# Four key buffers, page loads spread over the units, and the end of the attention laid out anew, in a fused four-layer kernel on one core

## The chip, the cores and the metric

One core of one Trainium2 chip runs the whole program. The metric is the device time of one execution in microseconds (us). The engines are TensorE (PE in the rows), VectorE (DVE), ScalarE (ACT), GpSimd (POOL) and SyncE (SP), which here only issues transfers. Each engine works through its own instructions in order and waits on semaphores.

## The reference, cut to what matters

```python
# x: 32 sequences of 32 tokens, 512 features
x = x + einsum('bsi,boi->bso', x, w0[adapter])            # layer 0
x = x + attention(x)                                      # layer 1
x = x + einsum('bct,bcd->bdt', x, w2[subject])            # layer 2
x = x + (x @ W.T + 2 * gated low-rank experts)            # layer 3

# attention: 32 query heads, 8 key/value heads of 128, scale 1/sqrt(128)
q, k, v = x @ Wq.T, x @ Wk.T, x @ Wv.T
q, k = rope(rmsnorm(q)), rope(rmsnorm(k))
k_all = concat(k_cache[pages[b]], k)    # 16 pages of 32 keys, and 32 new keys
v_all = concat(v_cache[pages[b]], v)
scores = where(valid, q @ k_all * scale, -1e30)
o = softmax(scores) @ v_all
out = o @ Wo.T
```

## The kernel before, in words

All is float32. A product that must be exact is split: each factor into a high part (rounded) and a low part (the rest), and TensorE does high x high, high x low and low x high. ScalarE writes high parts, VectorE low parts.

Stage A does layer 0 and the projections. The projections are cut in units of 128 tokens by 512 output columns: 80 for q and k (each normalised, turned by its position, transposed and stored to `qk_scratch`), then 16 for v (copied into one half of `square` by ScalarE and stored to `v_scratch`, line 461). `units(i)` holds eight units. SP stands in the middle of all of it: it fetches the next weights (`load_w`, line 365), stores units (line 391), and in `units(4)` also loads the cached keys of sequences 0 and 1, 16 pages each in one go (`load_pages`, line 377). GpSimd gathers the first values there (line 575).

Stage B is the attention. A pair is one sequence with one key/value head: 256 pairs, 32 to a tile of four sequences, eight pairs to a sequence. Each engine runs the same slots n = 0..31 per tile t. In slot n TensorE computes the scores of pair n (line 938), transposes the probabilities of pair n-2 (948), and multiplies those of pair n-3 by the values (970). VectorE adds the mask and takes the row's minimum (1257) and writes the low part of the keys of pair n+2 (1225). ScalarE copies the transposed probabilities (793), writes the high part of the keys of pair n+3 (750), and does exp, which also sums each row into `total` (807). In slots 3 and 4 of a sequence ScalarE splits q of the next one (760). GpSimd copies the probabilities of the new columns (625) and gathers values (575). `kt` holds the keys of two sequences. SP loads sequence b when the keys of b-2 are split (`s_klo`), and in its queue stand behind the 16 page numbers and pages the store of o of b-2 (477) and the new values of b (454).

Stage C multiplies o by Wo, one query head after another. o is not yet divided by the sums of exp. When the last pair is done, TensorE transposes `total` (line 1009), VectorE inverts it (1279), SP writes it to `inv_scratch` and loads it back broadcast over partitions (`inv_b`, line 501, 2 MB for each key/value head), beside o of that head (`o_raw`, 506) and its rows of Wo (498). GpSimd then divides each of the four query heads of a group (648), ScalarE writes high parts of o and Wo (826, 828), VectorE low parts (1287, 1291), and TensorE does 24 matmuls a head (1017). Groups alternate between two buffers (c = 0, 1). The weights of layers 2 and 3 are loaded by SP after the first two groups (535 to 549). Layers 2 and 3 follow.

## Time and profile before

| | |
|---|---|
| median of 3 runs | 1293.2 us (1292.87 to 1303.51) |
| the profiled execution: time / span | 1299.2 / 1297.4 us |
| stage A | 0 to 396 us |
| stage B | 396 to 1018 us |
| stage C | 1037 to 1240 us |
| layers 2 and 3 | 1240 to 1297 us |
| TensorE / VectorE / ScalarE / GpSimd busy | 91 / 65 / 63 / 50% of the span |

The profile is of one execution. An engine's idle time before an instruction is put down to what released it. Shares of the whole span mix the stages, so a stage is read from its own stretch.

### The profile page before, as it was taken

The page shows a single profiled execution, that of the slowest core. Times are in us where ns is not written, and L with a number is a line of the kernel's source. Part 1 is how long each engine was busy: PE and PEld are TensorE (multiplying, and loading weights), DVE is VectorE, ACT ScalarE, POOL GpSimd, SP SyncE. Part 2 cuts the span into 40 slices and gives each one's busy share as a digit, 9 for nine tenths or more (in the row PEclk, how much of TensorE's full clock was granted, in tenths as well). Part 3 has the DMA queues.
Part 4 walks back from the last instruction along what each step waited for, and adds up shares of the span by engine and source line. Part 5 has one row for each costly group of instructions (what it writes and reads, how often), then busy time and mean ns, then how long its engine had stood idle before and what let it go on. Part 6 is the DMA issues. An engine that isn't in the chain of part 4 may idle for free.

```text
span 1297.4 us, 27560 instructions
## 1 busy us (share of the span) xinstructions
PE 1177.1 (91%) x7914; PEld 1011.7 (78%) x7914; DVE 843.6 (65%) x1812; ACT 812.6 (63%) x1823; POOL 651.7 (50%) x630
## 2 busy tenths in 40 slices
PE   2899997899989999999998999999999496999998
PEld 1467775688878999899898999989899375777773
DVE  6568885698715777677776777767677363465552
ACT  2267676588827888788887878878788321222210
POOL 0356689888701555555564564545553343364300
PEclk9899999899999999999999999999999797999999
DMA  8999666755363898788898888898889559558101
GB/s 343 411 403 363 227 187 216 242 178 178 114 154 103 290 314 282 263 289 271 299 307 266 280 294 259 276 306 276 273 301 284 194 203 324 163 181 254 51 1 65
DMA packets 223261, 314.05 MB, mean 242 GB/s; under 512 B 20420, under 2 KB 184772, under 8 KB 214084
## 3 DMA queue, kind: packets, MB, share of 16 engines
q1 hardware_dynamic: 201826, 245.18, 56.6%
q0 software_dynamic: 20480, 67.13, 15.8%
q10 hardware_dynamic: 866, 0.79, 0.2%
q8 instruction: 27, 0.44, 0.1%
q14 instruction: 62, 0.51, 0.1%
HBM read 266.75 MB, written 46.27 MB: 241 GB/s over the span
## 4 chain that ended last, share of the span: by engine, by line
PE 47%; SPq 19%; issue 13%; DMA 8%; DVE 6%; POOL 3%; ACT 2%; DVEq 1%; ACTq 0%; POOLq 0%
PE proj_ps L875 13%; PE acc L1017 8%; SPq L377 8%; PE o_ps L970 8%; PE s_ps L938 6%; SPq L371 5%; PE pt_ps L948 3%; DMA kt<-kcache 3%; DMA w_sb<-w 2%; PE acc L1055 2%; PE turn_ps L887 2%; PE l_ps L863 2%; DVE wo_lo L1291 2%; DVE k_lo L1225 2%; POOL straight L585 1%
## 5 line engine op out<-in xcount | busy, mean ns | idle before, releaser
L575 POOL DMA_INDIRECT vt<-vcache,v_now x256 | 281.9, 1101 | 68.1 <-issue 56.5
L970 PE MATMUL o_ps<-probs_t,vt 128*128 128x128 f32 x2048 | 276.3, 279 | 10.1 <-DVE o_sb L1248 7.0
L1257 DVE CUSTOM_DVE_ANT_0 probs<-s_ps,mask 128x544 f32<-128x544 f32 x256 | 184.1, 719 | 128.4 <-issue 127.9
L970 PEld LDWEIGHTS o_ps<-probs_t,vt 128*128 128x128 f32 x2048 | 252.9, 194 | 14.4 <-issue 14.4
L1225 DVE TENSOR_TENSOR k_lo<-kt,k_hi 128x544 fp32r<-128x544 f32 x256 | 184.7, 722 | 31.2 <-ACT k_hi L750 31.2
L750 ACT ACTIVATE k_hi<-kt 128x544 fp32r<-128x544 f32 x256 | 166.7, 652 | 42.9 <-DMA kt<-kcache 42.6
L793 ACT ACTIVATE probs_t<-pt_ps 128x512 f32<-128x512 f32 x256 | 151.3, 591 | 64.0 <-PE pt_ps L948 61.9
L807 ACT ACTIVATE probs<-probs,low 128x544 f32<-128x544 f32 x256 | 189.6, 741 | 0.0
L625 POOL TENSOR_TENSOR new_p<-probs,small 128x128 f32<-128x128 f32 x64 | 36.8, 576 | 279.0 <-ACT probs L807 279.0
L938 PE MATMUL s_ps<-k_hi,q_hi 128*128 128x288 f32 (+1 forms) x512 | 171.4, 335 | 2.3 <-DVE low L1257 2.3
L948 PE MATMUL pt_ps<-const,probs 128*128 128x128 f32 x1024 | 155.7, 275 | 12.5 <-ACT probs L807 12.5
L875 PE MATMUL proj_ps<-w_hi,x1t_hi 128*128 128x512 f32 x384 | 160.0, 417 | 6.0 <-ACT square L781 3.3
L585 POOL TENSOR_TENSOR straight<-straight,crossed 128x512 f32<-128x512 f32 x80 | 113.9, 1424 | 92.9 <-DVE sumsq L1192 92.3
L875 PE MATMUL proj_ps<-w_hi,x1t_lo 128*128 128x512 f32 x384 | 151.9, 396 | 0.0
L875 PE MATMUL proj_ps<-w_lo,x1t_hi 128*128 128x512 f32 x384 | 151.4, 394 | 0.0
L938 PE MATMUL s_ps<-k_lo,q_hi 128*128 128x288 f32 (+1 forms) x512 | 148.4, 290 | 0.0
L938 PE MATMUL s_ps<-k_hi,q_lo 128*128 128x288 f32 (+1 forms) x512 | 148.4, 290 | 0.0
L648 POOL TENSOR_TENSOR o_raw<-o_raw,inv_b 128x1024 f32<-128x1024 f32 x32 | 91.4, 2885 | 111.2 <-DMA inv_b<-inv_scratch 97.1
L1017 PE MATMUL acc<-wo_hi,o_hi 128*128 128x512 f32 x256 | 102.7, 401 | 40.5 <-DVE wo_lo L1291 40.5
L826 ACT ACTIVATE o_hi<-o_raw 128x1024 fp32r<-128x1024 f32 x32 | 33.9, 1059 | 163.9 <-PE acc L1017 132.8
L948 PEld LDWEIGHTS pt_ps<-const,probs 128*128 128x128 f32 x1024 | 118.9, 141 | 14.1 <-ACT probs L807 14.1
L1287 DVE TENSOR_TENSOR o_lo<-o_raw,o_hi 128x1024 fp32r<-128x1024 f32 x32 | 58.6, 1831 | 106.5 <-ACT wo_hi L828 106.4
(112 smaller groups left out, 2197.1 us busy)
## 6 DMA issues: line engine op xcount, KB each, us to landing
kt<-kcache SPq DMA_DIRECT2D x512, 128.0 KB
w_sb<-w SPq DMA_DIRECT2D x33, 1024.0 KB, 11.4
w_raw<-wqkv SPq DMA_DIRECT2D x22, 1024.0 KB, 7.8
qk_scratch<-staged SPq DMA_DIRECT2D x80, 256.0 KB, 3.7
q_raw<-qk_scratch SPq DMA_DIRECT2D x32, 512.0 KB, 4.5
inv_b<-inv_scratch SPq DMA_DIRECT2D x8, 2048.0 KB, 15.9
o_scratch<-o_sb SPq DMA_DIRECT2D x31, 512.0 KB
o_raw<-o_scratch SPq DMA_DIRECT2D x7, 2048.0 KB, 11.6
```

The costliest lines, as they stand in the source:

```text
L575: pool.indirect_dma_start(vt[:, k, j], None, vcache.rearrange("r (f n) -> (r f) n", f=HALVES), bass.IndirectOffsetOnAxis(ap=v_now[:, c, f ...
L585: pool.tensor_tensor(straight[:, r], straight[:, r], crossed[:, c], ALU.add)\
L750: act.activation(k_hi[:, r].rearrange("d (a b) -> d a b", b=PSIZE), kt[:, c, :, hk * PSIZE:(hk + 1) * PSIZE], ACT.Copy).then_inc(s_khi, 1)
L793: act.activation(probs_t[:, n % 2], pt_ps[n % 2][:, :], ACT.Copy).then_inc(s_ptc, 1)
L807: act.activation(mine, mine, ACT.Exp, bias=low[:, n % 4:n % 4 + 1], scale=-1.0, accum_out=total[:, bass.ds(n % HK * NB + TB * t + n // HK, ...
L875: last = pe.matmul(proj_ps[n % 2][:, :], a[:, k, xs], w[:, c, k], start=(k == 0 and w is w_hi and a is x1t_hi), stop=(k == KC - 1 and a is ...
L938: last = pe.matmul(scores_ps[:, lo:hi], q[:, c, hk * P:(hk + 1) * P], k[:, r, lo:hi], start=(q is q_hi and k is k_hi), stop=(q is q_lo))
L948: last = pe.transpose(pt_ps[n % 2][:, j * P:(j + 1) * P], probs[:, n % (2 * PER), j * P:(j + 1) * P], ident)
L970: last = pe.matmul(o_ps[:, h, 0:P], vt[:, f, j, h * D:(h + 1) * D], probs_t[:, n % 2, j * P:(j + 1) * P], start=(j == 0), stop=False)
L1017: last = pe.matmul(acc[t][:, :], a[:, n % 2, t * P:(t + 1) * P], w[:, n % 2], start=(first and a is o_hi and w is wo_hi), stop=(last_head ...
L1225: dve.tensor_tensor(k_lo[:, r].rearrange("d (a b) -> d a b", b=PSIZE), kt[:, c, :, hk * PSIZE:(hk + 1) * PSIZE], k_hi[:, r].bitcast(F32).r ...
L1257: dve.tensor_tensor_reduce(probs[:, n % (2 * PER)], scores_ps, mask[:, n // HK % 2], -SCALE, 3e38, ALU.add, ALU.min, low[:, n % 4:n % 4 + 1])\
```

## The change

What it does:

- `kt` becomes four buffers (`K_KEPT`). SP loads the pages of sequence b+2 at the place where it loaded those of b, and q of b+1 behind the new values of b. The pages of sequences 0 and 1 are asked for two at a time, after each unit of `units(4)` and of `units(9)`; those of 2 and 3 right after stage A, before the first tile.
- The values projected in stage A go round four buffers (`V_RING`), two of them in `table`, which is not needed any more.
- The sums of all but the last two sequences (`NORMED` = 30) are transposed in slot 18 of the last tile and inverted in slot 19. Those of sequences 30 and 31 (`LATE` = 2) are inverted pair by pair on VectorE, and GpSimd multiplies the probabilities of each such pair before TensorE transposes them (`normalise`).
- While it does that for sequence 31, GpSimd also divides the first group of heads in halves of 15 sequences. VectorE copies o of the first head group of sequences 30 and 31 straight into `o_raw`.
- In stage C only 30 of 32 sequences are divided; the inverses are asked for when the group's divisions are done, and the second pair of groups stands ahead of the weights of layers 2 and 3.
- Stage C's tiles are laid out anew in memory, and the last tile is written out after the loop on TensorE and SP.

```diff
+V_RING = 4
+K_KEPT = 4
+LATE = 2
+NORMED = NB - LATE
+        LAST = PAIRS - TP
+        FIRST_LATE = TP - LATE * HK
+        TURN_TOTALS = FIRST_LATE + 2
...
-                    if isinstance(i, int) and i == GROUP_ITERS - 1 and n % GT == 2:
-                        load_pages(n // GT, n // GT)
+                    if isinstance(i, int) and i >= GROUP_ITERS - 1:
+                        b = 0 if i == GROUP_ITERS - 1 else 1
+                        load_pages(b, b, n * (NPP // BODY), NPP // BODY)
...
+            sp.wait_ge(s_qlo, 2)
+            load_q(2, 0)
+            for b in range(2, K_KEPT):
+                load_new_k(b, b)
+                load_pages(b, b)
...
                     sp.wait_ge(s_klo, HK * (b - 1))
-                    load_pages(b, c, with_new=True)
+                    if not isinstance(t, int) or b + 2 < NB:
+                        load_pages(b + 2, (m + 2) % K_KEPT)
+                        load_new_k(b + 2, (m + 2) % K_KEPT)
                     store_o(b - 2, c)
...
                     sp.wait_ge(s_pvn, HALVES * (b - 1))
                     load_new_v(b, c)
+                    if not isinstance(t, int) or b + 1 < NB:
+                        load_q(b + 1, 1 - c)
...
+            def load_pair(i):
+                for c in range(2):
+                    sp.wait_ge(s_onorm, HEADS * (i - 1) + G * (c + 1))
+                    load_inverse(2 * i + c, c)
+                    sp.wait_ge(s_olo, HEADS * (i - 1) + G * (c + 1))
+                    load_wo(2 * i + c, c)
+                    load_heads(2 * i + c, c)
+
+            load_pair(1)
...
+            def normalise(n):
+                x = n - FIRST_LATE
+                pool.wait_ge(s_inv_late, x + 1)
+                pool.tensor_tensor(probs[:, n % (2 * PER)], probs[:, n % (2 * PER)],
+                                   inverse_late[:, x:x + 1].to_broadcast([P, KEYS]), ALU.mult)\
+                    .then_inc(s_norm, 1)
...
             def turn_probs(p, n):
-                pe.wait_ge(s_exp, p + 1)
+                if isinstance(p, int) and p >= LAST + FIRST_LATE:
+                    pe.wait_ge(s_norm, p - LAST - FIRST_LATE + 1)
+                else:
+                    pe.wait_ge(s_exp, p + 1)
+                if isinstance(p, int) and p == LAST + TURN_TOTALS - 1:
+                    pe.wait_ge(s_inv, 1)
...
-                if n >= 2:
-                    act.wait_ge(s_vstored[n % 2], 16 * TB * (n // 2))
+                if n >= V_RING:
+                    act.wait_ge(s_vstored[n % V_RING], 16 * TB * (n // V_RING))
```

SP, from the new values of the first two sequences to the q of sequence 3. Before, the block of sequence 2 stands there and waits for the keys of sequence 0 (`s_klo`):

```order
L454 DMA vn<-v_scratch 128x2x128 [waits s_vstored1,s_vstored0]
...
L371 TENSOR_LOAD pages_all [waits s_klo]
L371 ISA x32
L383 DMA q_raw<-qk_scratch 128x1024
L384 DMA kt<-qk_scratch 128x256
...
L477 DMA o_scratch<-o_sb 128x1024 [waits s_o]
L454 DMA vn<-v_scratch 128x2x128 [waits s_pvn]
```

After (each TENSOR_LOAD stands before 16 page transfers, of which none is shown):

```order
L473 DMA vn<-v_scratch 128x2x128 [waits s_vstored2,s_vstored3,s_vstored1,s_vstored0]
...
L398 DMA q_raw<-qk_scratch 128x1024 [waits s_qlo]
L402 DMA kt23<-qk_scratch 128x256
L389 TENSOR_LOAD pages_all
...
L402 DMA kt01<-qk_scratch 128x256
L502 DMA o_scratch<-o_sb 128x1024 [waits s_o]
L473 DMA vn<-v_scratch 128x2x128 [waits s_pvn,s_qlo]
L398 DMA q_raw<-qk_scratch 128x1024
```

Three blocks of pages (sequences 2, 3 and 4) now stand between the q of sequence 2 and that of sequence 3.

GpSimd, from the gathers behind slot 15 of the last tile to the first division of the second group. Before:

```order
L575 DMA vt<-vcache,v_now 128x512 x4
L625 TENSOR_TENSOR new_p<-probs,small 128x128 [waits s_exp,s_nt] x3
L648 TENSOR_TENSOR o_raw<-o_raw,inv_b 128x32x32 [waits s_oin0]
L648 TENSOR_TENSOR o_raw<-o_raw,inv_b 128x32x32 x3
L648 TENSOR_TENSOR o_raw<-o_raw,inv_b 128x32x32 [waits s_oin1]
```

After:

```order
L615 DMA vt<-vcache,v_now 128x512 x4
L688 TENSOR_TENSOR probs<-probs,inverse_late 128x544 [waits s_inv_late] x2
L615 DMA vt<-vcache,v_now 128x512 [waits s_pv,s_rows]
...
L667 TENSOR_TENSOR new_p<-probs,small 128x128 [waits s_exp,s_norm,s_nt]
L688 TENSOR_TENSOR probs<-probs,inverse_late 128x544 [waits s_inv_late]
L681 TENSOR_TENSOR o_raw<-o_raw,inv_b 128x15x32 [waits s_oin0]
L688 TENSOR_TENSOR probs<-probs,inverse_late 128x544 [waits s_inv_late]
L681 TENSOR_TENSOR o_raw<-o_raw,inv_b 128x15x32
...
L681 TENSOR_TENSOR o_raw<-o_raw,inv_b 128x30x32 [waits s_oin1]
```

Sixteen multiplications of 544 columns and eight half heads have come into the last two sequences; the gathers of the last group stand singly between them.

SP, from the second group's loads of stage C on. Before:

```order
L498 DMA wo_raw1<-wo 128x2048
L506 DMA o_raw1<-o_scratch 128x32x128
L501 DMA inv_b1<-inv_scratch 128x4096
L535 DMA w3_sb<-w3 128x2048
...
L549 DMA w2_sb<-w2 32x32
...
L498 ISA [waits s_olo]
L498 DMA wo_raw0<-wo 128x2048
```

After:

```order
L514 DMA o_raw1<-o_scratch 128x32x128 [waits s_ostored1,s_ostored0]
L509 DMA inv_b1<-inv_scratch 128x3840
L559 DMA o_scratch<-o_sb 128x512 [waits s_o]
L509 DMA inv_b0<-inv_scratch 128x3840 [waits s_onorm,s_ostored1]
L506 DMA wo_raw0<-wo 128x2048 [waits s_olo]
L514 DMA o_raw0<-o_scratch 128x32x128
L509 DMA inv_b1<-inv_scratch 128x3840 [waits s_onorm]
L506 DMA wo_raw1<-wo 128x2048 [waits s_olo]
...
L579 DMA w3_sb<-w3 128x2048
```

The third and fourth group's loads have moved ahead of the weights of layers 2 and 3.

## Rows read from the trace of the kernel before

**Rows 1.** Two stretches: PE, PEld, DVE, ACT, POOL busy; clock; DMA share; GB/s.

```profile
396.00:978.00 582.00, 557.14 (x4830) 536.38 (x4829) 421.18 (x1111) 481.31 (x1079) 308.47 (x321) 0.98 0.84 276
1037.00:1240.00 203.00, 181.89 (x770) 146.34 (x771) 107.44 (x71) 47.36 (x60) 82.84 (x29) 0.96 0.58 189
```

**Rows 2.** VectorE's timeline: first pair of sequences 0, 1, 18, 19, 30 (start, length).

```profile
396.98 0.72 DVE L1257 CUSTOM_DVE_ANT_0 probs<-s_ps,mask 128x544 f32<-128x544 f32 x1 [9.10 <-issue]
413.86 0.72 DVE L1257 CUSTOM_DVE_ANT_0 probs<-s_ps,mask 128x544 f32<-128x544 f32 x1 [0.71 <-issue]
743.48 0.72 DVE L1257 CUSTOM_DVE_ANT_0 probs<-s_ps,mask 128x544 f32<-128x544 f32 x1 [0.74 <-issue]
761.61 0.72 DVE L1257 CUSTOM_DVE_ANT_0 probs<-s_ps,mask 128x544 f32<-128x544 f32 x1 [0.70 <-issue]
977.84 0.72 DVE L1257 CUSTOM_DVE_ANT_0 probs<-s_ps,mask 128x544 f32<-128x544 f32 x1 [0.74 <-issue]
```

**Rows 3.** Waits from 400 to 1010: total us, times, longest.

```profile
ACT k_hi L750 <- DMA kt<-kcache: 42.6, 21, 4.4
SPq L371 <- DVE k_lo L1225: 50.3, 18, 7.3
```

**Rows 4.** Chain that ended last, stretches from 406 and 735 (start, length, what).

```profile
408.28 0.98 SPq L371
...
753.16 5.51 issue
773.44 4.87 DMA kt<-kcache
```

**Rows 5.** SP's timeline at the start of the attention.

```profile
400.01 0.92 SPq L454 DMA_DIRECT2D vn<-v_scratch  x2
423.39 0.43 SPq L477 DMA_DIRECT2D o_scratch<-o_sb  x1
```

**Rows 6.** Busy times and clock behind a long wait, columns as in rows 1.

```profile
778.00:790.00 12.00, 9.50 (x67) 9.25 (x67) 6.97 (x19) 9.53 (x22) 4.54 (x6) 0.86 0.78 240
```

**Rows 7.** TensorE's timeline before the heads, and among them.

```profile
1037.04 0.77 PE L1017 MATMUL acc<-wo_hi,o_hi 128*128 128x512 f32 x1 [19.39 <-DVE wo_lo L1291]
1097.61 0.80 PE L1017 MATMUL acc<-wo_hi,o_hi 128*128 128x512 f32 x1 [11.73 <-DVE wo_lo L1291]
```

**Rows 8.** SP's and ScalarE's timeline around the first pages.

```profile
225.10 8.19 SPq L377 DMA_DIRECT2D kt<-kcache  x16
234.14 0.33 SPq L365 DMA_DIRECT2D w_raw<-wqkv  x1
243.07 0.63 ACT L681 ACTIVATE w_hi<-w_raw 128x512 fp32r<-128x512 f32 x1 [4.42 <-DMA w_raw<-wqkv]
```

**Rows 9.** ScalarE's and TensorE's timeline in the value units.

```profile
360.69 0.60 ACT L781 ACTIVATE square<-proj_ps 128x512 f32<-128x512 f32 x1 [4.18 <-DMA v_scratch<-square]
361.35 0.79 PE L875 MATMUL proj_ps<-w_hi,x1t_hi 128*128 128x512 f32 x1 [3.34 <-ACT square L781]
```

**Rows 10.** Transfers of q_raw, from issue to landing.

```profile
DMA to landing us min/median/max: 3.6/4.5/5.6
```

**Rows 11.** ScalarE's timeline: the split of the next q.

```profile
751.93 0.62 ACT L760 ACTIVATE q_hi<-q_raw 128x512 fp32r<-128x512 f32 x1
```

**Rows 12.** Instructions on o_raw and straight (ns min/median/max).

```profile
L648 POOL TENSOR_TENSOR o_raw<-o_raw,inv_b x32: 2318/2838/3387, 1028.5 to 1213.5; 128x1024 f32<-128x1024 f32 x32
L1287 DVE TENSOR_TENSOR o_lo<-o_raw,o_hi x32: 1224/1336/3402, 1032.4 to 1230.4; 128x1024 fp32r<-128x1024 f32 x32
L585 POOL TENSOR_TENSOR straight<-straight,crossed x80: 1272/1298/1770, 39.8 to 348.5; 128x512 f32<-128x512 f32 x80
```

**Rows 13.** The page's groups: the gathers (busy us, mean ns, idle before).

```profile
L575 POOL DMA_INDIRECT vt<-vcache,v_now x256 | 281.9, 1101 | 68.1 <-issue 56.5
```

**Rows 14.** Chain that ended last: the last four heads.

```profile
1217.49 22.06 PE acc L1017 x96
```

**Rows 15.** TensorE's waits from 1017 to 1240.

```profile
PE acc L1017 <- DVE wo_lo L1291: 40.5, 13, 19.4
```

More of the change, by code:

```diff
@@ L265, in build @@
         s_meansq = sem("s_meansq")
-        s_vstored = [sem(f"s_vstored{i}") for i in range(2)]
+        s_vstored = [sem(f"s_vstored{i}") for i in range(V_RING)]
         s_qkw = sem("s_qkw")
@@ L292, in build @@
         s_q = [sem(f"s_q{i}") for i in range(2)]
-        s_k = [sem(f"s_k{i}") for i in range(2)]
+        s_k = [sem(f"s_k{i}") for i in range(K_KEPT)]
         s_vnew = [sem(f"s_vnew{i}") for i in range(2)]
@@ L639, in _ @@
                 tile(t)
-            tile(NT - 1)
+            for x in range(TP // PER):
+                if x * PER < FIRST_LATE:
+                    new_columns(NT - 1, x)
+                else:
+                    late_group(x)
             def head(i, n):
@@ L996, in slot @@
                         new_values((n - 3) % TP // PER, arrived)
+                if isinstance(t, int) and t == NT - 1 and n == TURN_TOTALS:
+                    for f in range(HALVES):
+                        last = pe.transpose(pt_ps[1][:, f * P:(f + 1) * P], total[:, f * P:(f + 1) * P], ident)
+                    last.then_inc(s_totals, 1)
             pe.wait_ge(s_blank, 1)
@@ L1000, in _ @@
                 slot(0, n, True, n >= 2, n >= 3)
-            with pe.Fori(1, NT) as t:
+            with pe.Fori(1, NT - 1) as t:
                 for n in range(TP):
                     slot(t, n, True, True, True)
+            for n in range(TP):
+                slot(NT - 1, n, True, True, True)
             for n in range(3):
                 slot(NT, n, False, n < 2, True)
-                if n == 1:
-                    pe.wait_ge(s_ptc, PAIRS - 1)
-                    for f in range(HALVES):
-                        last = pe.transpose(pt_ps[0][:, f * P:(f + 1) * P], total[:, f * P:(f + 1) * P], ident)
-                    last.then_inc(s_totals, 1)
             def head(i, n, first, last_head):
@@ L1015, in head @@
                 for t in range(NT):
+                    if first and t == NT - PER:
+                        pe.wait_ge(s_o, GROUPS)
                     for a, w in ((o_hi, wo_hi), (o_hi, wo_lo), (o_lo, wo_hi)):
@@ L1258, in slot @@
                        .then_inc(s_low, 1)
+                if late and do_pair and n > FIRST_LATE:
+                    invert(n - 1 - FIRST_LATE)
                 if do_split:
```

211 lines of the change are left out of this document (130 added, 81 removed).

## The prediction

> **What bounds the kernel now.** I read the stages first. In the long attention stage TensorE is busy 557 of 582 us [rows 1], so what can be won there is waiting, not work. The starts of the sequences say how much. VectorE begins the first pair of sequences 0 and 1 at 396.98 and 413.86, of sequences 18 and 19 at 743.48 and 761.61, of sequence 30 at 977.84 [rows 2]. Sequence 18 takes 18.13 us: that is TensorE's own pace, since it is busy in nearly all of it. From sequence 1 to sequence 30 it is 29 sequences in 564.0 us, 19.45 each, so 564.0 - 29 x 18.13 = 38.2 us are lost. The waits name the thief: ScalarE sits before the key split for pages, 42.6 us in 21 waits [rows 3].
>
> Why the pages come late is in SP's queue. One sequence's page block runs from 408.28 to 423.39: 16 page numbers read into registers, then q, the new keys and 16 page transfers, 15.1 us [rows 4, 5]; store and new values follow, so 16.1. Once in four sequences comes 5.51 us at the loop's end [rows 4]. The last page lands 4.87 us after its issue [rows 4]. With two buffers a block starts when the keys of two sequences ago are split: 15.1 + 4.9 = 20.0 us after that against 18.13, and 25.5 at the loop's end. On average SP needs 16.1 + 5.5/4 = 17.5 us per sequence. That is under 18.13, so it is latency, not capacity; SP itself waited 50.3 us for the split [rows 3].
>
> Long waits cost twice: around 784 the granted clock is 0.86 of the upper level of 2.4 GHz, after TensorE had stood idle [rows 6].
>
> Behind the attention TensorE stands 19.39 us, until 1037.04, and later 11.73 us, until 1097.61 [rows 7].
>
> **The change part by part.**
>
> 1. The pages of sequence 0, in one go before. SP issues 16 from 225.10 on, and only at 234.14 can it fetch the next weights; ScalarE waits 4.42 us for them until 243.07 [rows 8]. Now two pages follow each unit. I take 4.5 us, the wait; 0 if GpSimd's backlog of gathers sets that stretch anyway, 6 with the slow clock behind it.
>
> 2. The ring of four value buffers. ScalarE waits 4.18 us for stored values, and TensorE 3.34 until 361.35 [rows 9]; the slow clock behind it and a smaller second wait bring this to about 5.7. But sequence 1's pages now stand on SP's queue in the last units before, about 2.4 us of them behind the last q/k store, which makes the first value stores late. I take 4.7, bounds 2 to 5.7.
>
> 3. The four key buffers. Pages are asked for two sequences (36 us) before use. All of the loss may go: 38.2. The other end is 0 (SP or the transfers become the bound, a rival below). I take 38.2, since SP's 17.5 fit in 18.13.
>
> 4. What the new order does to q at the start. SP is done with the first new values 400.93 - 396.98 = 3.9 us after sequence 0's first pair [rows 5, 2]. Then q of sequence 2 (0.4) and three blocks of new keys and pages (sequences 2, 3, 4), each 15.1 - 0.4 = 14.7, so 44.1; a store and new values (1.0), and only then q of sequence 3, issued at 49.5 and landed 4.5 later [rows 10] at 54. ScalarE splits that q 751.93 - 743.48 = 8.45 us after the first pair of the sequence before [rows 11, 2]. Sequence 2 starts 16.88 + 18.13 = 35.0 after sequence 0, so it wants q at 43.5. It waits 10.5 us with exp, transposed copies and key splits behind it, and TensorE with them. I take -11, with the slow clock and less the pipeline's slack. Bounds: -5 if blocks go faster with nothing to wait for, -16 if the transfers crowd. From then on SP gains 0.6 us a sequence; q of sequence 4 lands at about 69 and is wanted at about 72.
>
> 5. The last two sequences. GpSimd now multiplies each of 16 probability tiles by its inverse before TensorE may transpose it. This operation is not in the trace. GpSimd takes 1.30 for 512 columns and at least 2.32 for 1024 [rows 12], so 1.4 for 544 and 1.25 for the half head of 480. Let u be the start of sequence 30. GpSimd first has its four gathers, (281.9 + 68.1)/256 = 1.37 each [rows 13], and is free at u + 5.7. The eight tiles of sequence 30: 8 x 1.4, 4 gathers 5.5, two copies of new columns 1.0, sum 17.7. To the last tile of sequence 31: 8 x 1.4, 7 half heads 8.75, a copy 0.5, sum 20.5. The two engines also block each other: VectorE's subtraction o_lo takes 1.22 us alone and up to 3.40 beside GpSimd's division, which itself has a median of 2.84 against 2.32 [rows 12]. The key subtractions have the same form, so I add 2.4 and 3.0 us. Last tile: u + 49.3, some 10.6 us behind the natural u + 38.7. Then a half head and the new columns (1.7), their transpose and copy (0.7), the first head's high parts on ScalarE (1.7) and low parts on VectorE (1.9) and 0.2 between: first head matmul at u + 55.5. Before it is 1037.04 - 977.84 = u + 59.2. So the 19.39 us gap closes, but most of it goes into a slower attention end: +3.7. Bounds -6 (inverses land late, below) to +9 (no collisions).
>
> The Trainium skill bears on this: its page SBUF — State Buffer, section Who interferes with whom, says that a VectorE instruction with two SBUF inputs and a GpSimd instruction that reads SBUF exclude each other for the whole instruction. The o_lo rows agree, and it speaks against putting this work on GpSimd. Without it the sum would be 5.4 us better, with it as it stands.
>
> The one 1.8 us inversion and its wait in pair 17's transposes hide behind GpSimd's lateness. Were GpSimd in time, they would cost TensorE about 1.
>
> 6. The heads. Each is 22.06/4 = 5.51 us of TensorE [rows 14], 32 of them 176.4; the stage takes from 1037.04 to 1239.55, 202.5. Of TensorE's 40.5 us of waits here [rows 15], 19.39 lie before the stage, 11.73 go (the inverses and heads of the second pair are asked for ahead of the 32 small w2 loads, not behind them), and 9.4 stay: about 1.3 a group, the same collision of divisions with low parts. The w2 loads now stand before the third pair, for which I add 2. After: 176.4 + 9.4 + 2 = 187.8, a gain of 14.7. Bounds 8 to 20.
>
> **Sum.** 4.5 + 4.7 + 38.2 - 11 + 3.7 + 14.7 = 54.8 us. The profiled execution took 1299.2 (span 1297.4), and so 1244.4 after. It stands 6 us over the median of 1293.2; the same share, 0.9578, gives 1239 for the median.
>
> **The rivals.**
>
> A. SP or the transfers bind the attention. For it: transfers are busy 0.84 of the stage [rows 1], 0.90 at the new pace, and SP has only 0.6 us to spare a sequence. With page issues 0.06 us slower the pitch is 18.6 and 31 sequences lose 15: 1254. Against: SP waited for the split, not the reverse [rows 3].
>
> B. The other side, slower than before: the same mechanism, stronger. It decides at a pitch p at which the other terms, 54.8 - 38.2 = 16.6, are eaten: 19.45 + 16.6/31 = 20.0, when SP needs 2.5 us more per sequence than now, and each page issue 0.16 more. At 20.6 it costs 31 x 0.6 = 19: 1312. No row shows such an issue rate over a whole block.
>
> C. The inverses land late. GpSimd's first half head waits for the inverses, which cannot be asked for before pair 19, about u + 12; TensorE's transposes wait behind it. GpSimd gets there at about u + 27. A landing within 8 us (u + 20) is free; one of 16 to 22, as for later heads, stops everything for up to 7 and cools the clock: 9 us more, 1248.
>
> D. The costs I added are hidden: the divisions hardly collide and q of sequence 3 is 5 us less late: 1239 - 11 = 1228.
>
> E. The prefetch does not work as it says, some other wait takes the pages' place each sequence, and term 3 gives a third: 1239 + 25 = 1264.
>
> **How the numbers follow.** Forecast 0.50 (1232 to 1246), A 0.12, B 0.03, C 0.15, D 0.15, E 0.05. A difference under 1%, 13 us, is what a measurement of this kernel can't tell from none. The range takes in A, C and D and the bounds of terms 4 and 5, and leaves out B and E: 1222 to 1260. Faster by over 1% means under 1280: all but B and some of E's worse sisters, 0.94; within 1% 0.03; slower 0.03.
>
> **What would show it.** The first pairs of sequences lie 18.1 apart from sequence 4 on, and ScalarE's waits for pages are gone. One wait of about 10 us stands before the q split of sequence 3. In the last 16 pairs the pitch is about 2.9 us, and TensorE waits for GpSimd there. TensorE's first head matmul comes 3 us after its last attention matmul and 55 after the start of sequence 30. No wait of 11 us among the heads. It is wrong if the pitch stays over 18.6, if TensorE waits over 20 us in the last two sequences, or if the third pair of heads waits for its data.

## The result, and the profile after

| | before | after |
|---|---|---|
| median of the runs | 1294.46 us (4 runs, 1292.87 to 1303.51) | 1282.32 us (4 runs, 1281.22 to 1284.32) |
| profiled execution | 1299.2 us, span 1297.4 | 1282.67 us, span 1280.8 |

The ratio is 0.9894, 95% interval 0.9846 to 0.9942: about 1% faster, where 4% were forecast. The time lies outside the range of 1222 to 1260.

The stretches of the profile after, columns as in [rows 1]: the attention up to sequence 30, the last two sequences, the heads.

```profile
391.00:962.00 571.00, 547.53 (x4820) 530.65 (x4819) 420.64 (x1109) 480.53 (x1078) 307.69 (x321) 0.98 0.87 288
962.00:1022.00 60.00, 45.57 (x365) 41.18 (x363) 34.04 (x91) 35.40 (x76) 41.76 (x37) 0.94 0.53 177
1022.00:1223.00 201.00, 182.91 (x769) 146.20 (x770) 97.53 (x71) 47.39 (x60) 75.40 (x28) 0.97 0.57 186
```

VectorE's timeline after, as [rows 2]: the first pair of sequences 0, 2, 3, 8, 9, 30 and 31.

```profile
391.16 0.72 DVE L1357 CUSTOM_DVE_ANT_0 probs<-s_ps,mask 128x544 f32<-128x544 f32 x1 [9.10 <-issue]
...
426.13 0.72 DVE L1357 CUSTOM_DVE_ANT_0 probs<-s_ps,mask 128x544 f32<-128x544 f32 x1 [0.71 <-issue]
...
457.82 0.72 DVE L1357 CUSTOM_DVE_ANT_0 probs<-s_ps,mask 128x544 f32<-128x544 f32 x1 [0.72 <-issue]
...
548.39 0.72 DVE L1357 CUSTOM_DVE_ANT_0 probs<-s_ps,mask 128x544 f32<-128x544 f32 x1 [0.71 <-issue]
...
571.62 0.72 DVE L1357 CUSTOM_DVE_ANT_0 probs<-s_ps,mask 128x544 f32<-128x544 f32 x1 [0.71 <-issue]
...
962.34 0.72 DVE L1357 CUSTOM_DVE_ANT_0 probs<-s_ps,mask 128x544 f32<-128x544 f32 x1 [0.71 <-issue]
...
990.89 0.72 DVE L1357 CUSTOM_DVE_ANT_0 probs<-s_ps,mask 128x544 f32<-128x544 f32 x1 [0.68 <-issue]
```

Most sequences now take 18.11 us, the pace that was forecast. Seven do not. Sequence 2 takes 31.69 (457.82 - 426.13), that is 13.6 too many. Sequences 8, 12, 16, 20 and 24, each the first whose loads follow a pause at the end of SP's loop, take 23.23, 20.19, 21.36, 18.75 and 22.48, together 15.4 too many. Sequence 30 takes 28.55, 10.4 too many.

The waits of the whole execution show what took the place of the pages. The row of ScalarE's key split for pages [rows 3] is gone, and in its stead stand:

```profile
ACT q_hi L837 <- DMA q_raw<-qk_scratch: 25.3, 5, 12.1
...
PE acc L1107 <- DVE wo_lo L1391: 19.7, 8, 12.2
...
ACT square L858 <- DMA v_scratch<-square: 12.3, 3, 5.9
...
POOL probs L688 <- DVE inverse_late L1344: 8.8, 8, 2.8
...
DVE inverse L1351 <- PE pt_ps L1086: 6.2, 1, 6.2
```

TensorE's timeline, in brackets the idle time before and who ended it: in the third slot of sequence 30, at the first and at the seventeenth head.

```profile
970.01 1.12 PE L1035 MATMUL pt_ps<-const,probs 128*128 128x128 f32 x4 [3.46 <-POOL probs L688]
...
1021.95 0.47 PE L1107 MATMUL acc<-wo_hi,o_hi 128*128 128x512 f32 x1 [1.75 <-DVE wo_lo L1391]
...
1127.27 0.80 PE L1107 MATMUL acc<-wo_hi,o_hi 128*128 128x512 f32 x1 [12.20 <-DVE wo_lo L1391]
```

VectorE and GpSimd in sequence 30:

```profile
974.23 1.76 DVE L1351 RECIPROCAL inverse<-pt_ps 128x256 f32<-128x256 f32 x1 [6.21 <-PE pt_ps L1086]
```

```profile
967.37 1.46 POOL L615 DMA_INDIRECT vt<-vcache,v_now  x1 [0.30 <-issue]
968.85 2.16 POOL L688 TENSOR_TENSOR probs<-probs,inverse_late 128x544 f32<-128x544 f32 x2
973.61 0.98 POOL L615 DMA_INDIRECT vt<-vcache,v_now  x1 [2.61 <-PE o_ps L1057]
977.35 1.49 POOL L688 TENSOR_TENSOR probs<-probs,inverse_late 128x544 f32<-128x544 f32 x1 [2.75 <-DVE inverse_late L1344]
```

The 19.39 us ahead of the heads [rows 7] have shrunk to 1.75. But the first head matmul stands at 1021.95 - 962.34 = u + 59.6, where it was u + 59.2 before: the gap was filled by a slower attention. And the wait of 11.73 at the ninth head [rows 7] has become one of 12.20 at the seventeenth. SP's timeline there shows why:

```profile
1064.05 7.22 SPq L579 DMA_DIRECT2D w_sb<-w  x1
...
1074.33 27.53 SPq L593 DMA_DIRECT2D w_sb<-w  x32
1102.21 0.35 SPq L509 DMA_DIRECT2D inv_b<-inv_scratch  x1
```

The third pair's inverses are asked for at 1102.21, behind w3 (whose issue takes SP 7.2 us) and 27.5 us of w2 loads. What GpSimd then waits for is the `o_raw` of that group, asked for at 1103.31 and there at 1119.17:

```profile
1103.31 0.38 SPq L514 DMA_DIRECT2D o_raw<-o_scratch  x1
```

```profile
1119.17 10.12 POOL L681 TENSOR_TENSOR o_raw<-o_raw,inv_b 128x960 f32<-128x960 f32 x4 [32.72 <-DMA o_raw<-o_scratch]
```

By stages the 16.6 us of the two profiles are: 5.8 up to sequence 0 (396.98 - 391.16), 9.65 in sequences 1 to 29 (563.98 - 554.33), -0.4 in the last two, 1.4 in the heads (202.5 - 201.1), and 0.2 elsewhere.

### The profile page after: what moved, and what is told of

It reads as the page before. It is cut to its first block and busy times, and to the rows that moved or that the text cites. A ratio compares the mean times of both kernels' runs of the same rounds, so it can differ in the third digit from the quotient of the medians.

```text
span 1280.8 us, 27534 instructions
## 1 busy us (share of the span) xinstructions
PE 1171.8 (91%) x7914; PEld 1006.3 (79%) x7914; DVE 834.3 (65%) x1831; ACT 813.4 (64%) x1823; POOL 665.8 (52%) x650
## 5 line engine op out<-in xcount | busy, mean ns | idle before, releaser
L615 POOL DMA_INDIRECT vt<-vcache,v_now x256 | 286.3, 1118 | 70.6 <-issue 57.2
L681 POOL TENSOR_TENSOR o_raw<-o_raw,inv_b 128x960 f32<-128x960 f32 (+1 forms) x36 | 85.0, 2386 | 101.5 <-DMA o_raw<-o_scratch 88.2
L1387 DVE TENSOR_TENSOR o_lo<-o_raw,o_hi 128x1024 fp32r<-128x1024 f32 x32 | 53.7, 1680 | 106.6 <-ACT wo_hi L910 106.5
```

The source lines that it names most:

```text
L615: pool.indirect_dma_start(vt[:, k, j], None, vcache.rearrange("r (f n) -> (r f) n", f=HALVES), bass.IndirectOffsetOnAxis(ap=v_now[:, c, f ...
```

## The experiments

The profiles of kernels whose attention is the same differ there by up to 6.0 us (567.5 to 573.5 from sequence 0 to sequence 30), so small effects are read from the stage that the edit touches. Every ratio is to the kernel before, measured on the same chip. The experiments ran on several chips, on which the median of the kernel before was 1295.0 to 1298.6 us, so a difference of a few us between two medians of this section says little.

**1. q ahead of the page block.** Diff against the changed kernel, in `tile` of SP:

```diff
-                    sp.wait_ge(s_klo, HK * (b - 1))
-                    if ...: load_pages(b + 2, (m + 2) % K_KEPT)
+                    sp.wait_ge(s_qlo, 2 * b)
+                    if ...: load_pages(b + 2, (m + 2) % K_KEPT, q=(b + 1, 1 - c))   # q behind the page numbers
...
-                        load_q(b + 1, 1 - c)
```

> The changed kernel with one edit: SP asks for q of the next sequence before the page block of the one after that, not behind it. Theory: in the changed kernel ScalarE stands before the q split in the sequence before sequence 3 and in the first sequence of each pass of the loop (after SP's pause at the loop's end), and this made sequences 2, 8, 12, 16, 20 and 24 longer by 13.6 + 5.1 + 2.1 + 3.2 + 0.6 + 4.4 = 29 us. All of it goes: the median falls from 1282.3 to about 1253 to 1258, and the waits of ScalarE's q split for q fall from 25.3 us to under 5. Rival 1 (SP or the transfers are the bound once the pages are asked for early): the same time is then waited for pages, new keys or new values, and the gain is under 8 us. Rival 2: the lateness moves to the stores of o and the new values behind the pages, with TensorE waiting for new values in the first sequence of a pass: a gain of 15 to 20.

1275.12 us, ratio 0.9849 (0.9808 to 0.9891). The waits of the q split for q are nearly gone, and the stalls are now in the seventh pair of the same sequences. The waits of this kernel:

```profile
PEld o_ps L1067 <- DMA vn<-v_scratch: 14.4, 9, 5.2
```

The lateness moved on to the new values, as rival 2 has it; but the medians gained only 7.2 us and the profiles 8.4, about what rival 1 gives and half of what rival 2 gives. It is not q alone that was late, but whatever stands behind 15 us of pages.

**2. The new values too.** Four `vn` buffers, so that this load waits for nothing:

```diff
+                if q is not None: load_q(*q)
+                if v is not None: load_new_v(*v)
                 for j in range(few): ...
...
-                    sp.wait_ge(s_pvn, HALVES * (b - 1))
-                    load_new_v(b, c)
```

> The changed kernel with two edits: SP asks for q and also for the new values of the next sequence before the page block, and the new values have four buffers instead of two, so that this load needs no wait. With q alone moved, ScalarE's waits for q were gone but TensorE waited for new values in the same sequences (2 and the first of each pass of the loop), 14.4 us in all. Theory: SP starts the attention with three blocks of backlog and gains only 2 to 3 us in four sequences, so whatever stands behind the page block comes late; with both ahead of it the pages alone are late, which have 36 us to spare, and the stalls of sequences 2 to 24, 22 us in the profile with q alone moved, fall under 3: 1275 - 20 = 1255. Rival: SP is too late for the pages themselves (or for the store of o behind them, which frees VectorE's copies), and 10 us or more of waits stay as ScalarE's waits for pages or VectorE's before its copy of o: 1265 or more.

1268.1, ratio 0.9784 (0.9744 to 0.9824). The later stalls shrank to 3 us in all; sequence 2 kept 8.2. VectorE's timeline in it:

```profile
448.27 0.69 DVE L1345 COPY o_sb<-o_ps 128x512 f32<-128x512 f32 x1 [6.34 <-DMA o_scratch<-o_sb]
```

The time is the rival's (1265 or more), and so is what was left in sequence 2: the store of o, the third transfer that stands behind the pages.

**3. The store of o too**, as the store of sequence b - 3 at the head of block b.

> The kernel with q and new values asked for ahead of the page block, and one edit more: the store of o goes ahead of it too, as the store of the sequence three back. With q and new values moved, one stall of 9 us in sequence 2 was left, and there VectorE stood 6.3 us before its copy of o for the store that frees the buffer; the store had been queued behind the pages of sequence 4. Theory: nothing but pages and new keys is behind the block now, the stall of sequence 2 falls from 8.2 us to under 1 and the small ones later go: 1268 - 9 = about 1259. Rival: SP's backlog of three page blocks at the start was covered by that stall; the pages of sequence 4 or the new keys are late in its place, and ScalarE waits 5 us or more for them: 1264 or more.

1264.91, ratio 0.9763 (0.9716 to 0.9811). The time is again the rival's (1264 or more), though ScalarE waited for no pages. From sequence 3 to 29 every sequence took 18.11 or 18.12 us: this part of the theory holds fully. Sequence 2 lost 9.9, more than the 8.2 before, with VectorE again at its copy:

```profile
451.14 0.69 DVE L1350 COPY o_sb<-o_ps 128x512 f32<-128x512 f32 x1 [8.10 <-DMA o_scratch<-o_sb]
```

The reason is in SP's queue. The first line is the first store of o in the changed kernel, at the tail of the block of sequence 2; the second is the same store in this one, at the head of the block of sequence 3:

```profile
440.23 0.43 SPq L502 DMA_DIRECT2D o_scratch<-o_sb  x1
```

```profile
448.04 0.35 SPq L512 DMA_DIRECT2D o_scratch<-o_sb  x1
```

Counted from the start of sequence 0 that is 49.1 and 55.8 us. The edit brought this store ahead of no block of pages: it stands behind the same three, and now also behind the reading of 16 page numbers (5.4 us, from 442.6 to 448.0).

**4. The w3 loads behind the third pair, the w2 loads behind the fourth.**

```diff
             load_pair(1)
+            load_pair(2)
             sp.dma_start(w3_sb[:, :, :], w3).then_inc(s_late, 16)
...
+            load_pair(3)
             sp.wait_ge(s_subject, 16)
...
-            with sp.Fori(2, HK // 2) as i:
-                load_pair(i)
```

> The changed kernel with one edit: the loads of w3, a3, b3 and the residual come behind the third pair of output heads, and the 32 small w2 loads behind the fourth, on SP's queue. Theory: TensorE's wait of 12.2 us at the 17th head stands because the third pair's loads are queued behind these; it goes, and with the clock behind it the median falls by 11 to 13, to about 1270. Rival: the third pair's loads cannot start before its buffers are free and take 11 to 12 us to land whatever stands ahead, so a wait of 5 to 8 stays and the gain is 4 to 7. What would show a cost: TensorE waiting for w2 or w3 at the start of the next layers.

1276.17, ratio 0.9849 (0.9815 to 0.9883). In the trace the heads take from 1025.17 to 1212.34, 187.2 us against 201.1, and the seventeenth head waits:

```profile
1131.49 0.50 PE L1107 MATMUL acc<-wo_hi,o_hi 128*128 128x512 f32 x1 [1.15 <-DVE wo_lo L1391]
```

The stage gained 13.9, and the wait is gone, as the theory has it. The whole did not: the medians gained 6.1, within the 4 to 7 of the rival, whose remaining wait of 5 to 8 us did not occur. In the two profiles 3.2 of the 13.9 are lost ahead of the heads, where this edit touches nothing (first head at 1025.17 for 1021.95); the other three runs are 4 us slower than the profiled one, for a cause that no trace shows.

**5. The old tail.** The kernel before with the first half of the change (pages spread, four value buffers, four key buffers, the new order on SP).

> The kernel before with the first half of the change alone: pages of sequences 0 and 1 spread over the units, four value buffers, four key buffers and the new order on SP; the last two sequences, the inversion of the sums and the heads as before. It leaves q as late as in the changed kernel. Theory: the new tail gave almost nothing in the changed kernel (about +1 us by the times of its stages: the wait ahead of the heads of 19.4 us closed, but given back in the slower last two sequences and in the wait at the 17th head), so this one takes 1282 to 1285. Rival: in the new tail the faster front and the transfers bring the heads forward in a way the stages don't show, or the old tail now suffers from the earlier loads: 1290 or more. The other way: the last two sequences at TensorE's own pace and the old loads give 1278 or less.

1286.88, ratio 0.9924 (0.9892 to 0.9957), a little above the 1285 that was expected at most. Sequences 30 and 31 run at 18.11; from the start of sequence 30 to the end of the heads are 1226.89 - 965.65 = 261.2 us, in the changed kernel 1223.06 - 962.34 = 260.7. The new tail gave 0.5 us by these stages and 4.6 by the medians, which the spread of the attention can make, where 18.4 were forecast for terms 5 and 6.

**6. The totals apart.** Transposed in pair 19 into a free part of `o_ps`, inverted in VectorE's slot 20:

```diff
+                    if ... p == LAST + FIRST_LATE:
+                        pe.transpose(o_ps[:, 0, (x + 2) * P:(x + 3) * P], total[...], ident)   # x = 0, 1
...
-                if late and n == TURN_TOTALS + 1:  # wait, invert, then reduce
+                if late and n == FIRST_LATE + 4:   # reduce, then invert
```

> The changed kernel with one edit: the totals are transposed into a free part of the o_ps accumulator in pair 19 instead of the buffer of the transposed probabilities in pair 18, and VectorE inverts them two pairs later and behind its own reduction, so that neither it nor TensorE waits. Theory: this round trip (VectorE stood 6.2 us before the inversion, 1.8 us long, with the next reduction behind it, and GpSimd 2.6 and 2.8 us for TensorE and for the next inverse) is about half of the 10.4 us that sequence 30 took too long: 5 us less, about 1277. Rival: GpSimd's own work, 16 normalisations, 8 gathers and 8 half divisions after pair 16, sets the end; it only waits elsewhere, the last normalisation stays 52 to 54 us after the start of sequence 30, and the time stays within 1.5 us of 1282.

1282.82, ratio 0.9903 (0.9868 to 0.9938). Last pair at u + 48.1 instead of u + 49.5. The 5 us did not come, and this looked like the rival.

**7. A normalisation of 32 columns.** This kernel leaves out the other 512 of each tile.

> The changed kernel, but GpSimd normalises only 32 of the 544 columns of each of the last 16 probability tiles (this part of the computation is left out, so its output is not the reference's); all waits and the order stay. Theory: the last two sequences are slow by the latency of the ring VectorE inversion, GpSimd multiplication (1.1 to 1.5 us), TensorE transpose: with a multiplication of some 0.3 us the pitch of the last 16 pairs falls to near 2.26 us except for the stall at the inversion of all sums, the last pair starts 40 to 43 us after the start of sequence 30 instead of 49.5, and the whole takes 6 to 9 us less. Rival: gathers ahead of the first normalisation and the inversion's round trip make the loss: the stall of 9.9 us at the third pair of sequence 30 stays whole and the gain is under 4 us.

1272.44 in one run. Last pair at u + 43.8, first head at u + 52.1: the length of the multiplication is worth 7.5 us here. The interval of 8.7 us in sequence 30 stayed: each theory was right in its half. Most of these small multiplications took 0.64 us and not the 0.3 assumed, but a few took 0.24. The first line below began 0.17 us after a key split of VectorE, the second beside none:

```profile
973.07 0.64 POOL L688 TENSOR_TENSOR probs<-probs,inverse_late 128x32 f32<-128x32 f32 x1 [2.55 <-DVE inverse_late L1344]
...
1001.16 0.24 POOL L688 TENSOR_TENSOR probs<-probs,inverse_late 128x32 f32<-128x32 f32 x1 [1.11 <-DVE inverse_late L1344]
```

**8. The gathers spread, alone and with the totals apart.**

```diff
-                if fetch:
+                if fetch and not (isinstance(mine, int) and mine == GROUPS - 2):
...
-                        if early % 2 == 1:
-                            gather(1, 1, early // 2)
+                        gather(1, early % 2, early // 2)
```

> The changed kernel with the last 16 pairs laid out anew in two points: the totals transposed apart and inverted later (as in the run that did this alone, which gained nothing measurable), and the four gathers that GpSimd issued right ahead of its first normalisation spread over the first eight, one behind each second one. Theory: the stall of 9.9 us at the third pair of sequence 30 was made by these gathers (GpSimd came 3.5 us late to the first normalisation, TensorE stood, its clock fell, and then the round trip of the sums): without both it falls under 3 and the last pair starts 42 to 44 us after the start of sequence 30 instead of 49.5: 6 to 7 us less, about 1275.5. Rival: GpSimd is short of capacity in these pairs, so the gathers cost the same wherever they stand, each second pair takes over 3 us, and the gain stays under 2.

> The changed kernel with the four gathers that stood ahead of GpSimd's first normalisation spread over the first eight, and nothing else: the inversion of all sums stays as the change has it, in pair 19 on VectorE, with its wait in TensorE's transposes. Theory: the two stalls of that place add, 3.5 us and the fallen clock for the gathers, 1.5 for the round trip: the third interval of sequence 30 falls from 9.9 to 5 or 6 us and the last pair starts 44 to 45.5 us after the start of sequence 30, against 49.5 in the changed kernel and 42.9 with both. Rival: the gathers carry all of it, 43.2 or less. Other rival: the round trip, once GpSimd is in time, costs as much as both did, and the interval stays above 8.

With both: 1278.87 in the median of four (1275.5 expected), of which one took 5248 us, a single time that no trace covers; ratio 0.9838 (0.978 to 0.9896, without that run). The third interval of sequence 30 is 3.21 us, the last pair at u + 42.9, the first head at u + 53.0. TensorE's granted clock from 965 to 974 is 1.00 of its upper level; in the changed kernel it was 0.67 from 966 to 974, with TensorE idle for 3.46 us of that. The gathers alone: interval 4.87, last pair u + 44.7, first head u + 54.8, and still 1282.03 us in one run. The heads show where it went: from first to last they took 205.0 us, and the seventeenth came at 1126.45 against 1127.27 after, behind the same w2 loads. So the theory of the place holds, and what the gathers alone won in front of the heads was mostly waited away at the third pair. Experiment 11 shows that these loads are not all of it.

**9. No early divisions.**

> The changed kernel without the early divisions: GpSimd divides the first four heads only behind the last probability tile, in the heads stage, whole and not in halves among the last eight pairs. Theory: the pace of the last pairs is set by the latency of the ring inversion, normalisation, transpose, in which a half head of 1.2 us stands only now and then: sequence 31 speeds up by no more than 2 us, and the first head matmul comes at most 1 us earlier than 59.6 us after the start of sequence 30, or later, by the whole division of 2.4 us. Rival: GpSimd's capacity sets the end, 8 x 1.2 = 9.7 us of work leave it, and the last normalisation ends 5 us or more earlier.

1282.65 in one run. The last normalisation ends 2.7 us earlier (u + 51.0 against u + 53.7), and the first head stands at u + 59.7. GpSimd now waits for VectorE's inversions more:

```profile
POOL probs L688 <- DVE inverse_late L1337: 14.1, 11, 2.7
```

Of the 9.6 us of work taken from GpSimd 5.3 came back as waiting (14.1 against 8.8), and 2.7 were won at the last tile: mostly latency, not capacity.

**10. The pages of sequence 1 with those of sequence 0.**

> The changed kernel with one edit: the pages of sequence 1 are asked for with those of sequence 0, four after each of the same eight units, not in the last eight units before the value projections. Theory: these page issues stood on SP's queue ahead of the first value stores and ate half of what the four value buffers could give; without them the first value store is issued 2 to 3 us earlier against the units, ScalarE's first wait for a stored value of 5.9 us falls to about 3, and sequence 0 starts 2 to 3 us earlier, at about 388.5. Rival: SP needs 1.93 us to issue the four stores of a unit and this, with the landing, sets the pace of the value stage whatever stands ahead: the wait moves to a later unit and sequence 0 starts within 1 us of 391.2. A cost would show as a wait for weights in the units with four pages each.

1282.65 in one run; sequence 0 starts at 389.46, 1.7 earlier than 391.16. Since single runs of an unchanged front differ by 1.1 (391.16 to 392.25), this start alone says little. The stages say more. ScalarE's first value unit comes at 348.26 (346.75 in the changed kernel), and from it to sequence 0 are 41.2 us instead of 44.4, with one wait for a stored value left:

```profile
ACT square L858 <- DMA v_scratch<-square: 3.3, 1, 3.3
```

So the theory holds in the value stage, with 3.2 us; 1.5 were lost in the q/k units ahead of it in this run. In the four kernels with this edit and others together sequence 0 starts at 387.50 to 389.11, and in each the value stage takes 41.2 us.

**11. The edits together.** 1, 2, 4 and 10 in one; then with the stores of o (3), the totals and the gathers (6, 8).

> All edits together that take work off the places where SP is late: q and new values ahead of the page block with four buffers of new values, w3, w2 and the residual behind the third pair of heads, the pages of sequence 1 asked for with those of sequence 0. Theory: the gains add: 25 us of stalls in the attention, 13.9 us in the heads stage, 2 at the start: 1282 - 38 = about 1243. Rival: part of each was cover for another, or the transfers come closer to their limit: 1255 or more.

1251.98, ratio 0.9653 (0.9592 to 0.9714), where 1243 were expected. In its trace sequences 8 to 25 lose 10.4 us again, and VectorE waits for stores of o six times, 10.8 us in all (10.3 in experiment 2, where 6.3 of them lay in sequence 2). So with only q and the new values ahead, the passes behind the pause were not safe. The longest of these waits behind sequence 2:

```profile
851.02 0.69 DVE L1345 COPY o_sb<-o_ps 128x512 f32<-128x512 f32 x1 [2.94 <-DMA o_scratch<-o_sb]
```

> Everything that the runs point to in one kernel: the store of o, q and the new values ahead of the page block with four buffers of new values; w3, w2 and the residual behind the third pair of heads; the pages of sequences 0 and 1 together; the totals apart and the gathers spread in the last 16 pairs. Theory: the gains of the single runs add, 1252 for the three first as measured together, less 8 for the stall of sequence 2 and the small ones, less 6 in the last two sequences: about 1239. Rival: the last sequences give nothing (GpSimd's capacity) and half of the stall of sequence 2 stays: 1247 or more.

1246.01, ratio 0.9613 (0.9576 to 0.9650), just inside the rival's side (1247 or more was its number, 1239 the theory's). Sequences 3 to 29 all keep the pace, sequence 2 kept 9.3 us. The tail gave less than it should: the first head comes at u + 53.2 against u + 58.7 in the kernel without these edits, but the heads take 194.3 us against 190.0, so 1.2 of 5.5 us arrive. In the two kernels of experiment 12, with the same tail, they take 191.3 and 189.1. The w2 loads stand behind the fourth pair in all of them; what lengthens the heads there is not shown.

**12. What is left in sequence 2.** The stores of the first sequences a block earlier than the rest:

```diff
-    o=None if isinstance(t, int) and b < 3 else (b - 3, 1 - c))
+    o={2: (0, 0), 3: None}[b] if isinstance(t, int) and b < 4 else (b - 3, 1 - c))             # best3
+    o={2: (0, 0), 3: (1, 1), 4: None}[b] if isinstance(t, int) and b < 5 else (b - 3, 1 - c))  # best4
```

> The kernel of all edits with one more: the first store of o (sequence 0) is asked for ahead of the pages of sequence 4, a block earlier than the order of the later sequences has it. Theory: VectorE's wait for this store was what is left of SP's backlog of page blocks at the start; the stall in sequence 2 (9.4 us in one interval, 9.3 in the sequence) goes, and the median falls from 1246.0 to 1235 to 1238. Rival: another load of that block comes late in its place, and 5 us or more of it stay: 1240 or more.

> The kernel of all edits with the first two stores of o (sequences 0 and 1) asked for a block earlier than the later ones; for this the second pass of SP's loop is written out, so one pause at the loop's end is gone as well. Theory: the stall of 9 to 10 us that went from sequence 2 to sequence 3 when only the first store was moved is SP's backlog of page blocks; with both stores ahead of their blocks sequence 3 keeps the pace (18.1 to 19) and only the lateness of q in sequence 2 (3.7 us of ScalarE's wait, 4.5 of the sequence) stays: the median falls by 5 to 7, to about 1240. Rival: the next transfer is late in its turn (the third store, or new values) and the time stays at 1245 to 1247.

1246.57 (0.9576 to 0.9632 around 0.9604), where 1235 to 1238 were expected, and 1242.70 (0.9583, 0.9556 to 0.9609), between theory and rival. The stall did not go, it moved: from the seventh pair of sequence 2 to that of sequence 3 (7.03 us) and then of sequence 4 (6.86), each time to the first store of o that stands a block later than its predecessors. The moved stores went out 40 us (the first) and 57 us (the second) after the start of sequence 0, and VectorE waited for neither; the next one followed at 73 and 90 us and was late. So what counts is the place in SP's queue; the cure would be fewer blocks before the first stores, which was not tried.

## Why the prediction was wrong

**Terms 1 and 2, the start.** 9.2 predicted, 5.8 measured. The wait for weights [rows 8] is gone as said, and the same q/k unit near the end comes 3.5 us earlier (its square on ScalarE at 341.79 for 345.27), for 4.5 predicted. The value stage gave 2.3 for 4.7: ScalarE still waits 5.9 us for a stored value, because the first value store is issued at 357.76 against 357.03 before, although its unit is 3.5 us earlier. The pages of sequence 1 ahead of it are the term that was mis-sized: the prediction named them and took 1 us off for them, and experiment 10 puts them at 3.2. Without them the value stage gained 46.7 - 41.2 = 5.5 us, near the 5.7 worked out for the four buffers.

**Term 3, the keys.** Right in mechanism and size: waits for pages 42.6 us before, none after, pitch 18.11 for 18.13 predicted. Rival A, a pitch of 18.6, did not occur (its own sum is a little off: 16 issues of 0.06 us more make 18.5, and 11 us). Rival E came nearest: another wait did take the pages' place, not in each sequence but in six; it cost 18 us more than forecast, where E had 25.

**Term 4, the order of q.** This step failed, not in sequence 2 but behind it. ScalarE waited 12.07 for q of sequence 3 (10.5 predicted) and the sequence lost 13.6 (11 predicted). Then the prediction said that SP gains 0.6 us a sequence from there on and let the matter rest with q of sequence 4. Two things were wrong in that. The 17.5 us of SP was a mean over a pause that comes whole: 5.5 us in one sequence of four. And q's landing, which took 4.5 us in the median before [rows 10] (longest 5.6), takes longer behind a block of pages:

```profile
DMA to landing us min/median/max: 3.9/7.4/9.2
```

For sequence 9 the row of SP and that of ScalarE's split say it:

```profile
553.01 1.08 SPq L398 DMA_DIRECT2D q_raw<-qk_scratch  x1
```

```profile
561.54 0.63 ACT L837 ACTIVATE q_hi<-q_raw 128x512 fp32r<-128x512 f32 x1 [4.60 <-DMA q_raw<-qk_scratch]
```

It is issued by 554.1, at the end of a block that began late, lands 7.4 us later, and was wanted 8.45 after the start of sequence 8 [rows 11, 2], at 556.8. So 13.6 + 15.4 = 29 us went where 11 were priced: 18 of the 38 that were missed. Experiments 1 to 3 show that the order was the cause: with only pages and new keys behind the urgent transfers, all of it goes from sequence 3 on. In sequence 2 itself 9.9 us stay in experiment 3, because the first store of o still stands behind the first three blocks.

**Term 5, the last two sequences.** +3.7 predicted, -0.4 measured. The sentence that failed is that the inversion and its wait "hide behind GpSimd's lateness". The sum for GpSimd was not too small. Its instructions of this stretch, in the groups by form (busy, mean ns, idle before):

```profile
L688 POOL TENSOR_TENSOR probs<-probs,inverse_late 128x544 f32<-128x544 f32 x16 | 20.7, 1298 | 8.8 <-DVE inverse_late L1344 8.8
L681 POOL TENSOR_TENSOR o_raw<-o_raw,inv_b 128x480 f32<-128x480 f32 x8 | 9.6, 1204 | 0.0
L615 POOL DMA_INDIRECT vt<-vcache,v_now x8 | 8.7, 1091 | 4.2 <-PE o_ps L1057 2.6 <-issue 1.3
```

With 3.2 for the new columns that is 42.2 us of work up to u + 55.2, under the 51.0 (49.3 and 1.7) estimated to that point: the normalisation took 1.08 us undisturbed and 1.49 beside VectorE, where 1.4 and a surcharge were taken. Up to the end of the last tile, u + 53.7, it is 40.6 us of work for 49.3, so GpSimd stood idle for 13.1 us, and of these the sum had only the gaps between gathers. That the last tile came no more than 4.4 us later than predicted is partly luck: two errors of opposite sign. What was left out are waits in a ring: GpSimd waits for VectorE's inversion, TensorE for GpSimd's tile, VectorE for TensorE's transposes of the sums, GpSimd again. The four gathers, which the prediction placed rightly ahead of the first normalisation, started it (TensorE 3.46 late at 970.01, its transposes then 1.12 for 0.60 us, the granted clock down to 0.67), and the inversion carried it on, 9.86 us between two pairs. By the first head the gathers alone are worth 4.8 us (59.6 - 54.8) and both 6.6; the totals alone 1.5.

The two engines do hold each other up. VectorE's split of q took 1.58 us beside GpSimd's normalisation (979.44 to 980.94) and ended 0.54 after it; its usual time is 0.69:

```profile
979.90 1.58 DVE L1323 TENSOR_TENSOR q_lo<-q_raw,q_hi 128x512 fp32r<-128x512 f32 x1
```

The rule cited ahead (the Trainium skill, SBUF — State Buffer, Who interferes with whom) calls the ports that the two engines share an exclusive lock. The trace agrees, in both directions: the other q split and the two slow key splits of this stretch (1.93, 1.31 and 1.32 us) also ended 0.56 to 0.58 us after a GpSimd instruction, and GpSimd's multiplication took 0.4 us longer when it began beside a key split, whether it had 544 columns (1.49 for 1.08) or 32 (0.64 for 0.24, experiment 7). But the price was lower than assumed: 20.7 - 16 x 1.08 = 3.4 us on GpSimd, where 5.4 were added on top of 1.4 for each tile. The four slow splits cost VectorE 3.3 us.

**Term 6, the heads.** +14.7 predicted, +1.4 measured. The 176.4 + 9.4 were right: with the w2 loads moved (experiment 4) the stage takes 187.2 us. The term that was mis-sized is the 2 us for these loads ahead of the third pair: it measured 13.9. The 32 alone take 27.5 us of SP's queue and the issue of w3 7.2, and the third pair's o, asked for only then, is there 15.9 us later (1119.17 - 1103.31).

The misses add up: 3.4 (terms 1 and 2) + 18 (term 4) + 4.1 (term 5) + 13.3 (term 6) = 38.8, of 54.8 - 16.6 = 38.2.

**The rivals.** Of the three signs of being wrong that the prediction gave, one occurred: the third pair of heads waits for its data. C did not occur: GpSimd's first half division, at 996.27, waited for nothing. D was half right: the collisions cost less than was added for them and the divisions hardly collide in the attention (1.20 us each), but q of sequence 3 was no less late. The forecast needed one rival that it lacked: that a queue which is ahead on average is late in the sequence after its pause.

## What to carry to other kernels

When a queue gets work asked for earlier, list everything that now stands behind that work, for each consumer its due time, and check the worst pass of the loop (pause included), not the mean; give the small urgent transfers the head of each block and enough buffers to need no wait. Then look in the queue whether the transfer is really asked for sooner: a place at the head of the next block can be later than one at the tail of the last. A term of "+2" for 32 issues ahead of a needed load must be multiplied out like any other. Where several engines hand one tile round, sum the latencies of the ring, not the work of the busiest engine; and a gain ahead of a stage whose loads are late is waited away there, so such faults have to be mended from the end.

## What the runs showed of the hardware

Transfers of q of the same size landed in 7.4 us instead of 4.5 in the median when they were issued behind sixteen page transfers rather than ahead of them, at 0.87 and 0.84 busy transfer engines. With q ahead of the pages again the median was 5.4 in experiment 3 and 4.2 in the first kernel of experiment 11.

The time to issue the same 1.9 MB of inverses went with what SP had asked for just before. Of the eight issues in the changed kernel those with at most 2 MB just ahead took 0.33 to 0.35 us, and those right behind 3 to 5 MB (the rows of Wo and o, once other inverses too) 6.0 to 11.39. The issue of w3, 1 MB, took 7.22 behind 3 MB.

```profile
1031.47 0.33 SPq L509 DMA_DIRECT2D inv_b<-inv_scratch  x1
...
1103.95 11.39 SPq L509 DMA_DIRECT2D inv_b<-inv_scratch  x1
```

The 32 small w2 loads took 0.32 us each to issue in the median, but 27.53/32 = 0.86 us of the queue each with the instructions between them. A GpSimd multiplication by a broadcast column took 1.08 us for 544 columns and 0.24 for 32, and 0.4 us more when it began beside a key split of VectorE.
